# Serving the next group's front among the in-projection chunks and the out projection, with the slice softmax taken head by head

## What was changed

PE now serves 4 points among the tokens, 1 after the time steps, 18 inside the chunks (two in each, one after half of its products), 2 after the small products, 4 around the scan, and 10 in the out projection; none in the U products. Chunk 0 moves ahead of 6, and the PSUM banks follow the new order. The turn of the maxima, its copy and the selector matmul go; ACT takes one exponential of 64 columns for each of the 8 heads, with the negated maximum as its bias, and the sum of the columns by its accumulator, so that DVE's sum goes too. In the scan, the diagonal term gets two buffers and is added by a step of its own (`whole`) ahead of the wait for the decays, the ranges get three buffers, and the segment sums and the turns become steps of their own. In the output, the statistics of a graph follow one graph later.

```diff
...
-        Rf = T("Rf", [P, 2, 2, N])
+        Rf = T("Rf", [P, RS3, 2, N])
...
-        BANK = {8: 1, 4: 2, 5: 3, 6: 1, 7: 2, 0: 3, 1: 1, 2: 2, 3: 3}
...
+        BANK = {8: 1, 4: 2, 5: 3, 0: 1, 6: 2, 7: 3, 1: 1, 2: 2, 3: 3}
+        ORDER = (8, 4, 5, 0, 6, 7, 1, 2, 3)
...
-                    if p == 2 and j < GB:
-                        pe.wait_ge(s_nm, b + 1)
-                        wait(pe, s_mT, b)
-                        pe.transpose(psm, nm[:, :], IDB[:, :]).then_inc(s_mt, 1)
...
                     if p == 3:
-                        if j < GB:
-                            pe.wait_ge(s_mT, b + 1)
-                            pe.matmul(PS[:, 5, :], mT[:, :], SELH[:, :], start=False, stop=True,
-                                      skip_group_check=True).then_inc(s_lm, 1)
...
-                    def split3(o, wh_, wl_, xh_, xl_, s, n=KC, arrive=None):
+                    def split3(o, wh_, wl_, xh_, xl_, s, n=KC, arrive=None, stops=()):
 
                         for k in range(n):
                             if arrive is not None:
...
                             pe.matmul(o, wh_(k), xh_(k), start=(k == 0), stop=False)
                             pe.matmul(o, wh_(k), xl_(k), start=False, stop=False)
                             last = pe.matmul(o, wl_(k), xh_(k), start=False, stop=(k == n - 1))
-                        if s is not None:
-                            last.then_inc(s, 1)
+                            if k == n - 1 and s is not None:
+                                last.then_inc(s, 1)
+                            if k in stops:
+                                point()
                         return last
...
                         last.then_inc(s_st, 1)
-                        if c % 2:
-                            point()
+                        point()
...
                     def chunk(m, s):
                         split3(PS[:, BANK[m], :], lambda k: winh[:, k, m * P:(m + 1) * P],
                                lambda k: winl[:, k, m * P:(m + 1) * P], lambda k: sth[:, k, :],
-                               lambda k: stl[:, k, :], s)
-                        point()
+                               lambda k: stl[:, k, :], s, stops=(1, 3))
...
                     chunk(4, s_u)
                     chunk(5, s_u)
                     pe.wait_ge(s_c1, g * 5 + 1)
-                    chunk(6, s_u)
+                    chunk(0, s_z)
...
                     pe.wait_ge(s_c1, g * 5 + 2)
+                    chunk(6, s_u)
+                    pe.wait_ge(s_c1, g * 5 + 3)
                     chunk(7, s_u)
-                    pe.wait_ge(s_c1, g * 5 + 3)
-                    chunk(0, s_z)
+                    pe.wait_ge(s_zs, g * 4 + 1)
+                    chunk(1, s_z)
                     pe.wait_ge(s_c1, g * 5 + 4)
-                    chunk(1, s_z)
+                    chunk(2, s_z)
...
                     point()
 
                     pe.wait_ge(s_c1, g * 5 + 5)
-                    chunk(2, s_z)
-
-                    pe.wait_ge(s_xs, g + 1)
-                    pe.sem_inc(s_null, 1)
...
-                    pe.wait_ge(s_zs, g * 4 + 1)
                     chunk(3, s_z)
 
-                    def ahead(t):
+                    def segments(t):
                         n = g * NT + t
                         pe.wait_ge(s_Rf, n * 2 + 1)
...
-                        pe.matmul(PS[:, 0, :], UF[:, :], Rf[:, t % 2, 0, :], start=True, stop=False)
+                        pe.matmul(PS[:, 0, :], UF[:, :], Rf[:, t % RS3, 0, :], start=True, stop=False)
...
-                    def points(k):
-                        for _ in range(k):
-                            point()
-                    ahead(0)
-                    points(1)
-                    ahead(1)
-                    points(2)
+                    pe.wait_ge(s_xs, g + 1)
+                    pe.sem_inc(s_null, 1)
+                    for t in range(NT):
+                        last = pe.matmul(PS[:, 0, t * 8:(t + 1) * 8], xdh[:, t * P:(t + 1) * P], S8[:, :],
+                                         start=True, stop=True)
+                    last.then_inc(s_xd, 1)
+                    turned(0)
+                    point()
+                    segments(0)
+                    segments(1)
+                    turned(1)
+                    point()
                     scan(0)
-                    points(2)
-                    ahead(2)
-                    points(2)
+                    segments(2)
+                    turned(2)
                     scan(1)
-                    points(2)
-                    ahead(3)
-                    points(2)
+                    segments(3)
+                    turned(3)
+                    point()
                     scan(2)
-                    points(2)
                     scan(3)
-                    points(3)
+                    point()
...
                             pe.wait_ge(s_ms, g + 1)
                         split3(PS[:, m, :], lambda k: whoh[:, k, m * P:(m + 1) * P],
                                lambda k: whol[:, k, m * P:(m + 1) * P], lambda k: ygh[:, k, :],
-                               lambda k: ygl[:, k, :], s_ot)
-                        point()
+                               lambda k: ygl[:, k, :], s_ot, stops=(1, 3) if i % 2 else (0, 2, 3))
...
-                            point()
...
-                        if 1 <= j < GB + 1:
-                            dve.wait_ge(s_E, b)
-                            wait(dve, s_sw, b - 1)
-                            dve.tensor_reduce(Z[:, :], E[:, :].rearrange("p (h g) -> p h g", g=G), AX.X, ALU.add)
-                            dve.drain()
-                            dve.reciprocal(rZ[:, :], Z[:, :]).then_inc(s_rz, 1)
...
                     if p == 1 and j < GB:
                         dve.wait_ge(s_lg, b + 1)
-                        wait(dve, s_mt, b)
+                        wait(dve, s_E, b)
                         dve.tensor_reduce(nm[:, :], PS[:, 5, :].rearrange("p (h g) -> p h g", g=G),
                                           AX.X, ALU.max, negate=True).then_inc(s_nm, 1)
                         if j < GB - 1:
                             norm(g, j + 1)
                     if p == 2 and j < GB - 1:
                         norm_low(g, j + 1)
+                    if p == 3 and j < GB:
+                        dve.wait_ge(s_E, b + 1)
+                        wait(dve, s_sw, b)
+                        dve.reciprocal(rZ[:, :], Z[:, :]).then_inc(s_rz, 1)
...
-                    point()
-                    token_low(0)
-                    token_low(1)
-                    token_low(2)
-                    token_low(3)
+                    for c in range(KC):
+                        point()
+                        token_low(c)
                     point()
...
+                    def tap(i, back):
                         m = CONV[i]
-                        w = 3 * (m - 4)
-                        dve.wait_ge(s_c0, g * 5 + i + 1)
+                        w = 3 * (m - 4) + 2 - back
+                        if back == 1:
+                            dve.wait_ge(s_c0, g * 5 + i + 1)
+                        else:
+                            dve.wait_ge(s_t1, g * 5 + i + 1)
...
-                        dve.scalar_tensor_tensor(dst[:, :, 1:], u[:, :, 0:G - 1], cw[:, w + 1:w + 2],
-                                                 dst[:, :, 1:], ALU.mult, ALU.add)
-                        dve.drain()
-                        dve.scalar_tensor_tensor(dst[:, :, 2:], u[:, :, 0:G - 2], cw[:, w:w + 1],
-                                                 dst[:, :, 2:], ALU.mult, ALU.add)
-                        dve.drain().then_inc(s_c1, 1)
+                        dve.scalar_tensor_tensor(dst[:, :, back:], u[:, :, 0:G - back], cw[:, w:w + 1],
+                                                 dst[:, :, back:], ALU.mult, ALU.add).then_inc(s_t1 if back == 1 else s_c1, 1)
...
+                    def whole(t):
+                        n = g * NT + t
+                        dve.wait_ge(s_G, n + 1)
+                        dve.tensor_tensor(Gm[:, t % GS, :], Gm[:, t % GS, :], Gt[:, t % 2, :], ALU.add)\
+                           .then_inc(s_Gs, 1)
+
                     def weigh(t):
                         n = g * NT + t
-                        dve.wait_ge(s_G, n + 1)
+                        dve.wait_ge(s_Dec, n + 1)
+                        dve.wait_ge(s_Gs, n + 1)
                         wait(dve, s_Y, n - 1)
-                        dve.tensor_tensor(Gm[:, t % GS, :], Gm[:, t % GS, :], Gt[:, 1, :], ALU.add)
-                        dve.wait_ge(s_Dec, n + 1)
-                        dve.drain()
                         dve.tensor_tensor(W[:, t % 2, :], Dec[:, :], Gm[:, t % GS, :], ALU.mult).then_inc(s_W, 1)
...
-                    point()
+                    whole(0)
                     weigh(0)
                     point()
+                    whole(1)
                     weigh(1)
-                    point()
```

(190 more changed lines are left out.)

45 lines of the change are left out of this document (21 added, 24 removed).

## What the kernel has to compute

```python
# fx, xm = projections of x, (B, H=8, N=128, P=64)
sw = jax.nn.softmax((xm @ W_slice.T + b_slice) / temp, axis=-1)          # 8 heads x 64 slices
snorm = sw.sum(2)
st = jnp.einsum('bhnc,bhng->bhgc', fx, sw) / (snorm + 1e-05)[..., None]
st = st.transpose(0, 2, 1, 3).reshape(B, G, D_INNER)                     # 64 tokens x 512
ot = _hydra(st, ...)   # zxbcdt = st @ in_w.T; convolution of 3 taps and silu over the tokens;
                       # a scan in both directions; gate by silu(z); rms norm; @ out_w.T
ot = ot.reshape(B, G, H, P).transpose(0, 2, 1, 3)
out = jnp.einsum('bhgc,bhng->bhnc', ot, sw).transpose(0, 2, 1, 3).reshape(B, N, D_INNER)
return out @ out_w.T + out_b
```

## Baseline

| | |
|---|---|
| median of 3 runs | 1893.48 us (1881.88 to 1901.87) |
| profiled execution, its own time | 1893.04 us |
| its span in the profile | 1891.2 us |
| mean granted clock of PE | 0.856 |
| PE busy | 1312.6 us (69%) |
| PEld busy | 940.1 us (50%) |
| DVE busy | 1113.3 us (59%) |
| ACT busy | 892.1 us (47%) |
| POOL busy | 931.0 us (49%) |

### Profiler output for the unedited kernel

How to read it: one execution, slowest core, us unless ns; L and a number is a source line. 1 busy time by engine, 2 the same in 40 slices (tenths; PEclk the granted TensorE clock), 3 DMA queues, 4 the chain that set the end, 5 groups by cost and what they waited for, 6 DMA issues and landing times. The chain is left out here.

```text
span 1891.2 us, 40894 instructions
## 1 busy us (share of the span) xinstructions
PE 1312.6 (69%) x13301; PEld 940.1 (50%) x13382; DVE 1113.3 (59%) x2655; ACT 892.1 (47%) x1893; POOL 931.0 (49%) x1020
## 2 busy tenths in 40 slices
PE   3578836878888788887888879757930002999980
PEld 3466624445464454644545445336830001999970
DVE  6478855665756556565465664456862111777764
ACT  2467725454545544445445454325731112667650
POOL 0278813461724617346173370712706774777770
PEclk9699967999999999999989999877555555999995
DMA  4391020000000000000000000020001112444438
GB/s 120 40 144 21 0 102 1 1 1 1 1 2 1 1 1 1 2 1 1 2 1 2 1 1 2 1 111 1 1 0 41 52 54 68 134 140 137 139 98 267
DMA packets 105968, 80.15 MB, mean 42 GB/s; under 512 B 10908, under 2 KB 100648, under 8 KB 105206
## 3 DMA queue, kind: packets, MB, share of 16 engines
q1 hardware_dynamic: 88694, 57.42, 13.1%
q0 software_dynamic: 8704, 16.93, 2.5%
q10 hardware_dynamic: 8448, 4.20, 0.7%
HBM read 33.66 MB, written 31.74 MB: 35 GB/s over the span
## 5 line engine op out<-in xcount | busy, mean ns | idle before, releaser
L1345 POOL TENSOR_TENSOR t_b_sw<-t_b_E,t_b_rZ 128x512 f32<-128x512 f32 x64 | 69.4, 1085 | 298.9 <-DVE t_b_rZ L1114 293.0
L2167 POOL DMA_INDIRECT moe_outs<-t_f_yo,t_f_XR x144 | 173.3, 1204 | 79.0 <-issue 57.3
L2014 POOL DMA_INDIRECT moe_rows<-t_d_XR,t_d_pos x128 | 123.0, 961 | 75.3 <-issue 40.4
L2076 PE MATMUL PS<-t_IDB,t_f_XR 128*128 128x128 bf16 x288 | 28.2, 221 | 184.7 <-DMA t_f_XR<-moe_rows 184.0
L1351 POOL TENSOR_TENSOR t_b_swb<-t_b_sw,t_b_swb 128x512 bf16<-128x512 f32 x64 | 76.6, 1197 | 106.0 <-ACT t_b_swb L1446 102.6
L2091 PE MATMUL PS<-t_f_xT,t_d_wall 128*128 128x256 bf16 x432 | 118.8, 275 | 2.2 <-issue 2.0
L2092 PE MATMUL PS<-t_f_xT,t_d_wall 128*128 128x256 bf16 x432 | 118.3, 274 | 0.0
L2093 PE MATMUL PS<-t_f_xT,t_d_wall 128*128 128x256 bf16 x432 | 118.3, 274 | 0.0
L894 PE MATMUL PS<-t_b_stl,t_b_winh 128*128 128x512 bf16 x288 | 112.6, 391 | 2.1 <-issue 1.1
L2076 PEld LDWEIGHTS PS<-t_IDB,t_f_XR 128*128 128x128 bf16 x288 | 19.4, 99 | 185.9 <-DMA t_f_XR<-moe_rows 185.9
L895 PE MATMUL PS<-t_b_sth,t_b_winl 128*128 128x512 bf16 x281 | 109.5, 390 | 0.0
(11 more groups left out here) (388 smaller groups left out, 4652.4 us busy)
## 6 DMA issues: line engine op xcount, KB each, us to landing
t_f_wt<-t_d_wall SPq DMA_DIRECT2D x72, 192.0 KB
moe_rows<-t_a_fill SPq DMA_DIRECT2D x1, 9360.0 KB, 75.7
t_f_XR<-moe_rows SPq DMA_DIRECT2D x72, 130.0 KB
t_g_y<-moe_outs SPq DMA_DIRECT2D x32, 256.0 KB, 5.9
t_X<-in_x SPq DMA_DIRECT2D x8, 512.0 KB, 7.4
out_x<-t_X ACTq DMA_DIRECT2D x16, 256.0 KB, 6.0
t_d_w<-in_dw SPq DMA_DIRECT2D x1, 3072.0 KB, 14.6
t_b_WinT<-in_bWin SPq DMA_DIRECT2D x1, 2336.0 KB, 8.5
```

Source lines behind the costliest of these rows:

```text
L2014: pool.indirect_dma_start(XS, bass.IndirectOffsetOnAxis(pos[:, k, b:b + 1], 0), XR[:, r, k, j, :], None).then_inc(s_sc[r], 16)
L2167: pool.indirect_dma_start(YS, bass.IndirectOffsetOnAxis(XR[:, r, j, P:P + 1].bitcast(I32), 0), yo[:, r, j, :], None, bounds_check=2 * C["B ...
```

## Expected

PE was taken to bound the chunks, and a chain between engines the scan. From 1893 us, 47 came off in seven groups, about 5 in the last group's scan and 8 in the first front: 1833 us, range 1785 to 1890.

## On the chip

The kernel now needs 1.4% more time.

The changed kernel takes 1916.62 us (median of 4 runs, 1914.08 to 1918.58); in the same job the kernel before took 1889.9 us. The ratio is 1.0135, 95% interval 1.0077 to 1.0194: slower by 1.35%, where 1833 us were forecast.

The account below looks back on a forecast made before the run.

Parts of the forecast that it names:

- Eight exponentials cost ACT about 1.5 us more for each graph: Softmax on ACT: eight exponentials of 64 columns, 0.26 us each, replace one of 0.60; 12 us more for each group.
- ACT, busy 59.4 of 119.7 us, can hold that: Middle group with the next front: ACT's busy time was said to leave room for the added 12 us of exponentials.
- 8 us gained in the first front, whose graphs lose the round trips: First front: its 8 graphs lose the turn and selector matmul, two round trips on PE; about 8 us less.
- The scan falls to 23, out projection 20, U 18 us; the last group gains 5 us: Group stages: scan from 35.5 to about 23 us, out projection about 20, U about 18; last group's scan about 5 less.
- Chunks with 25 points take 36 plus 14, some 51 us: Chunk stage, bound by PE: 36 us alone plus 14 for 25 points of the front, some 51 us.
- The order of points as a whole: Groups with a front: points moved from scan to chunks; group of 113 us with stalls, 6.7 less in 7 groups, 47.
- The way to no gain: Chunk stage: short exponentials cost 0.5 us each, ACT and DVE bind, 60 us, kernel 1900; within 1% 0.15, slower 0.10.

## Afterwards

### Why the prediction was wrong

The main cause of the loss is the exponentials per head, which hold ACT ahead of a copy that PE waits for. Eight exponentials of 64 columns, each with its accumulator read, hold ACT for 2.32 us for each graph. With a single exponential in their place (0.58 us, one maximum for all heads of a row, sums by VectorE), and all else as changed, the kernel took 0.991 of the time before instead of 1.0135. Taking the accumulator reads out alone (1.58 us, sums by VectorE) gave 1.0029. Three lengths of the same block, three times in that order: each microsecond of it costs the 64 graphs 1.2 to 1.4% of the kernel, some 40% of the time by which ACT is held longer.

The first front, which runs alone, shows the path. The block stands ahead of TT, ACT's copy of the turned slice tokens out of PSUM; PE waits for TT before its next slice products, and behind these stands the turn of the next graph's inputs, which ACT copies (`xnT`). From one `xnT` to the next a steady round took 8.71 us with the block of 2.32, 7.98 with 1.58 and 6.93 with 0.58 us: what remains beside the block is 6.35 to 6.40 us each time, so here the block is paid in full. In the kernel before, the one exponential of 0.60 us stood behind TT and outside this round, which took 5.65 us. The change moved the exponentials ahead of TT, which the forecast did not price.

- *Eight exponentials cost ACT about 1.5 us more for each graph.* Nearly right: 1.72 us more (2.32 against 0.60), the exponential with its bias 0.33 us and the read 0.22, overlapping to 0.29 for the pair. The Trainium skill, "ScalarE: Activation LUTs", section "What ACT_TABLE_LOAD costs", gives about 280 ns plus 0.833 ns a column for an ACTIVATE whose bias is a pointer, which makes an estimate of 333 ns for 64 columns; the trace, with 326 ns, agrees.
- *ACT, busy 59.4 of 119.7 us, can hold that.* This is the step that failed. The share of busy time did not show who waits behind the block in ACT's program order. PE waited 74.0 us for TT, before 0.7 us; with the block at 1.58 us it was 54.7, at 0.58 us 23.9. Moving the copy alone is not enough: with TT ahead of the block this wait fell to 8.2 us and the first front became 12 us shorter, but the mean group only 0.9 us, and the kernel took 1.0089. Other steps stand behind the same block (token copies, `xnT`, conversions); that it is they which hold the groups was not shown. In the chunk stage ACT was busy 42.65 of 61.7 us, PE 46.43, so neither was full. The Trainium skill, "Perfetto Trace Analysis", section "Optimizing Scalar/DVE Operations", says that larger operations can help where the engine is saturated and that breaking instructions up may help where an unsaturated engine causes bubbles elsewhere; here an unsaturated ACT caused the bubbles, and the larger operation was the cure.
- *8 us gained in the first front, whose graphs lose the round trips.* The sign was wrong, and no row stood behind the 8 us: the first front became 20.4 us longer (53.5 to 73.9), the largest single part of the 23.5 us of longer span. No back hides it there. From its first copy of `xnT` to the first token copy it took 52.0 us before, 72.5 with eight exponentials and 59.7 with one. So 12.8 us go with the length of the block; the other 7.7 were not taken apart. What the lost round trips are worth by themselves is not shown, since in every run without them the exponentials also stand ahead of TT or are eight. With one exponential in the old order of points a group was 1.9 us shorter than before (116.8 us), the first front 8.3 us longer, and the kernel took 1.0008 of the time before.
- *The scan falls to 23, out projection 20, U 18 us; the last group gains 5 us.* Right in the main: 20.5, 20.5 and 17.3 us, and 3.6 us.
- *Chunks with 25 points take 36 plus 14, some 51 us.* Mis-sized: 61.7 us. Of the 10.7 us that were missed, some 6 are the points: with one exponential the stage still took 57.4 us, with the softmax of before 57.0. PE was busy 49 to 52 us in them; the sum of PE work alone left out the waits between engines. PE's wait for the low halves of the tokens, which DVE subtracts, rose from 4.1 to 31.3 us over the kernel, and was 21.5 with one exponential. The profile before had the higher price: with 15 points the stage took 48.5 us, without a front 36.0, so 0.83 us a point and not 0.56; 25 at that price make an estimate of 57 us. The other 4.3 us are the long exponentials. So the 15.0 us won in the scan were given back among the chunks (13.2) and in the out projection (3.5), against 1.4 won in U: a group stayed at 120.0 us instead of 113.
- *The order of points as a whole.* It was forecast as the gain of the change. By itself, with the softmax of before, it measured 1.0042; with one exponential, 0.9909 against 1.0008 in the old order; with eight, 1.0135 against 1.0468. Where one exponential takes all the columns, it moves work from the scan to the chunks more than it fills idle time. So without the long block the forecast, 0.968 of the time before, would have been missed too.
- *The way to no gain* (short exponentials at 0.5 us each, chunks bound by ACT and DVE waiting for each other at 60 us, 1900 us). Its chunk stage came, with 61.7 us, but not its price: a pair starts every 0.29 us, and what PE waited for longest was TT. No gain had a chance of 0.25, and slower, which came, 0.10.

What stays open: why the eight exponentials cost less in the new order of points (1.0135 against 0.9909 with one, 2.3%) than in the old (1.0468 against 1.0008, 4.6%). Eight exponentials instead of one made a group 9.6 us longer in the old order (PE's wait for TT 111.2 us against 59.4), and 3.7 us in the new (74.0 against 23.9); which of the moved steps makes the difference was not taken apart.

### What to carry to other kernels

When work moves to an engine that "has room", look at what stands behind the new block in that engine's program order and who waits for it; the block's length is paid there, in full or in part, whatever the busy share. Price it also in the stretch where nothing hides it, here a pipeline's first round. And when steps are moved out of a stage with idle time into one whose bounding engine is nearly full, count the longer stage with its waits: the saving in the first is not the gain. One maximum for all heads of a row is a shorter block, but not a softmax for every input: a head whose logits all lie far below the row's maximum can lose its sum to underflow, which no run here takes up.

### What the runs showed of the hardware

- The accumulator of an activation is read by an instruction of its own, 219 ns on average for 128x1; it overlaps its neighbours and adds 0.09 us between starts (0.29 us for a pair; without it 1.58/8 = 0.20 us).
- PE's granted clock in the windows of the first fronts was 0.77 of full speed before, 0.64 in the changed kernel and 0.56 with one exponential, so it does not go with the length of the front (54.0, 73.7 and 61.0 us). At 0.56 each of the 128x512 logits matmuls took 0.61 to 0.63 us; in a group of the same kernel, at 0.93, their median was 0.38 us. By the Trainium skill, "TensorE: Matmul & The Clock Gate", section "Part 1: The HAM clock gate", the array runs at 1.2 or at 2.4 GHz; the two durations are in keeping with these two levels.
